# Window attention in float32: the logits turned as two row tiles of 49 rows, each into its own PSUM bank

### Which function is being tuned?

```python
q = (xw @ w_q).reshape(-1, N, NH, HS).transpose(0, 2, 1, 3) * scale      # N = 49, NH = 8, HS = 16
k = (xw @ w_k).reshape(-1, N, NH, HS).transpose(0, 2, 1, 3)
v = (xw @ w_v).reshape(-1, N, NH, HS).transpose(0, 2, 1, 3)
attn = jnp.einsum('bhnd,bhmd->bhnm', q, k)
attn = jax.nn.softmax(attn + bias[None], axis=-1)
o = jnp.einsum('bhnm,bhmd->bhnd', attn, v)
o = o.transpose(0, 2, 1, 3).reshape(-1, N, Cc)
o = o @ w_o + b_o
...
x = x + _L0_conv_ref(_ln_c(x), L0_conv_w_q, L0_conv_w_k, L0_conv_w_v, L0_conv_w_o, L0_conv_b_o, L0_conv_rel_bias)
t = _to_tokens(x)
t = t + _L0_ffn_ref(_ln_t(t), L0_ffn_W, L0_ffn_V, L0_ffn_gamma, L0_ffn_beta)
```

### What does the change do?

The eight transposes of a batch, each of 113 x 98 logits, become sixteen of 49 x 98: each window is turned by itself, on the row tile that begins at row 0 or 64, window 0 into bank 0 of `p_bank` and window 1 into bank 1. The order of the columns in `p_bank` and `pT` changes with it, and so does which window the score matmuls put in which half, so that the values and the ones find their columns. One wait for the copy of the denominators now stands ahead of all transposes; before, the first four waited for the copy of the product and the other four for that of the denominators.

```diff
@@ phase_a, TensorE, body
                         pe.wait_ge(shifted, b + 1)
+
+                        at_least(pe, evac["D"], b)
+                        pe.sem_inc(t_begun, 1)
                         for g in range(GP):
-                            at_least(pe, evac["D" if g else "av"], b)
                             for j in range(HP):
-                                mm = nc.tensor.transpose(p_bank[0:N2, g, 128 * j:128 * j + QR],
-                                                         lg[(d - 2) % 4][:, j, g, :], identity[0:QR, 0:QR])
+                                for i in range(2):
+                                    rows = slice(64 * i, 64 * i + N)
+                                    mm = nc.tensor.matmul(p_bank[0:N2, i, 64 * (HP * g + j):64 * (HP * g + j) + N],
+                                                          lg[(d - 2) % 4][rows, j, g, :], identity[rows, rows],
+                                                          is_transpose=True, start=True, stop=True,
+                                                          skip_group_check=True, tile_position=(64 * i, 0))
                         mm.then_inc(t_psum, 1)
...
-                                w = WB * d + 2 * g + i
+                                w = WB * d + GP * i + g
...
-                                col = ((w // 2 * HP + j) * 2 + w % 2) * N
+                                col = (w * HP + j) * N
...
-                                                  pT[d % 2][:, :].rearrange("p (g j e) -> p g j e", g=GP, j=HP)[:, :, j, :],
+                                                  pT[d % 2][:, :].rearrange("p (w j e) -> p w j e", w=WB, j=HP)[:, :, j, :],
```

More of the change, by code:

```diff
@@ L149, in phase_a @@
         shifted = sem("shifted")
+        t_begun = sem("t_begun")
         t_psum = sem("t_psum")
```

### What does the profiler show before the change?

One profiled execution on the slowest core, in us unless ns is written; L12 is line 12 of the kernel. 1 busy time (PEld: TensorE's weight loads), 2 busy tenths in 40 slices (PEclk: granted clock), 3 DMA queues, 4 the chain that ended last, 5 costly groups with the idle time before them and its releaser, 6 DMA issues. The chain is left out here.

```text
span 5515.2 us, 260286 instructions
## 1 busy us (share of the span) xinstructions
PE 5367.5 (97%) x103687; PEld 4263.6 (77%) x103687; DVE 4222.7 (77%) x8904; ACT 4087.8 (74%) x9010; POOL 3947.2 (72%) x2071
## 2 busy tenths in 40 slices
PE   7999999999999999999999999999999998899987
PEld 5777777777777777777777777777777776788776
DVE  6888888888888888888888888888888887233333
ACT  6777777777777777777777777777777775555554
POOL 5888888888888888888888888888888888000000
PEclk9999999999999999999999999999999999999999
DMA  4555555555555555555555555555555554999998
GB/s 118 160 160 158 158 161 157 157 162 156 157 162 157 158 161 157 159 158 158 161 156 156 163 156 158 160 158 159 157 156 163 157 156 134 373 415 415 401 370 322
DMA packets 544184, 1050.54 MB, mean 190 GB/s; under 512 B 99730, under 2 KB 301442, under 8 KB 544130
## 3 DMA queue, kind: packets, MB, share of 16 engines
q1 hardware_dynamic: 544130, 1049.79, 60.6%
HBM read 522.97 MB, written 314.70 MB: 152 GB/s over the span
## 5 line engine op out<-in xcount | busy, mean ns | idle before, releaser
L307 POOL TENSOR_TENSOR lg<-lg,mx 113x784 f32<-113x784 f32 x1024 | 1547.1, 1511 | 346.8 <-DVE mx L621 345.5
L615 DVE TENSOR_TENSOR lg<-s_bank,bias 113x784 f32<-113x784 f32 x1024 | 993.2, 970 | 585.0 <-PE s_bank L388 520.2
L472 ACT ACTIVATE pT<-p_bank 98x784 f32<-98x784 f32 x1024 | 844.3, 824 | 623.3 <-PE p_bank L372 593.3
L621 DVE TENSOR_REDUCE mx<-lg 113x16 f32<-113x784 f32 x1024 | 993.4, 970 | 56.9
L372 PE MATMUL p_bank<-identity,lg 113*98 113x113 f32 x8192 | 961.8, 260 | 3.7 <-ACT ou L484 2.5
L372 PEld LDWEIGHTS p_bank<-identity,lg 113*98 113x98 f32 x8192 | 839.7, 127 | 93.2 <-issue 55.8
L280 POOL TENSOR_TENSOR rs<-tok_var,minus_half 112x14 f32<-112x14 f32 x261 | 676.2, 2591 | 228.2 <-DVE tok_var L573 216.5
L295 POOL TENSOR_TENSOR acc<-acc,usq 112x896 f32<-112x896 f32 x256 | 744.3, 2908 | 0.0
L885 ACT ACTIVATE y<-bbank,c_col,a_col 128x256 f32<-128x256 f32 x816 | 460.3, 564 | 347.8 <-PE bbank L847 310.8
L954 DVE TENSOR_TENSOR yo<-bbank,xr 128x512 f32<-128x512 f32 x392 | 262.4, 689 | 524.5 <-DMA out<-yo 378.0
L388 PEld LDWEIGHTS s_bank<-kB,qT 32*49 32x49 f32 x32768 | 384.7, 118 | 358.0 <-issue 285.2
(11 more groups left out here) (107 smaller groups left out, 9378.4 us busy)
## 6 DMA issues: line engine op xcount, KB each, us to landing
xr<-x_rec SPq DMA_DIRECT2D x102, 2048.0 KB, 15.7
x_rec<-rec SPq DMA_DIRECT2D x256, 784.0 KB, 5.3
va<-vv SPq DMA_DIRECT2D x1024, 192.0 KB
xs<-in_x SPq DMA_DIRECT2D x256, 392.0 KB, 4.8
rec<-in_x SPq DMA_DIRECT2D x256, 392.0 KB
rden<-rden_rows SPq DMA_DIRECT2D x256, 392.0 KB
out<-yo SPq DMA_DIRECT2D x98, 1024.0 KB, 11.3
va<-vv SPq DMA_DIRECT2D x512, 8.0 KB
```

Source lines behind the costliest of these rows:

```text
L307: nc.gpsimd.tensor_tensor(lv, lv, mx[d % 2][:, :, None].to_broadcast([QR, NH * GP, N]), ALU.subtract).then_inc(shifted, 1)
L472: nc.scalar.activation(pT[d % 2][:, :].rearrange("p (w n) -> p w n", n=N), p_bank[0:N2, :, :].rearrange("p g (w n) -> p (g w) n", n=64)[:, ...
L615: nc.vector.tensor_tensor(lg[d][:, :, :, :], s_bank[0:QR, :, 0:GP * N2].rearrange("p j (g e) -> p j g e", g=GP), bias[:, :, None, :].to_br ...
L621: nc.vector.tensor_reduce(mx[d % 2][:, :], lg[d][:, :, :, :].rearrange("p j g (h m) -> p (j g h) m", m=N), AX_X, ALU.max).then_inc(max_rea ...
```

### What were the times without the change?

| | us |
|---|---|
| median of 3 runs | 5520.65 (5516.57 to 5521.81) |
| the profiled execution, its time | 5517.36 |
| its span | 5515.2 |
| TensorE (PE) busy | 5367.5 (97%) |
| VectorE (DVE) busy | 4222.7 (77%) |
| ScalarE (ACT) busy | 4087.8 (74%) |
| GpSimd (POOL) busy | 3947.2 (72%) |
| turning the logits, L372 PE, 8192 transposes | 961.8 |
| the exponential, L472 ACT, 1024 times | 844.3 (824 ns each) |
| copying the product with the values, L484 ACT, 1024 times | 348.4 (340 ns each) |

### Faster or slower?

Change in run time: -0.59%.

| | before | after |
|---|---|---|
| median, same chip | 5518.61 us (5501.26 to 5523.06) | 5484.51 us (5473.47 to 5493.43) |
| ratio, 95% interval | | 0.9941 [0.9923, 0.9958] |
| profiled execution, span | 5515.2 us | 5482.0 us |

What follows compares the result with a forecast made beforehand. The prediction took TensorE to bound the attention phase. Saving 0.26 to 0.39 us a batch, 270 to 400 us over 1024 batches, less about 40 us for waits, gave 5220 us, with a range of 5090 to 5400.

Steps and rivals of the forecast that it cites:

- TensorE sets the pace: Attention phase: TensorE is busy 3996 of 4000 us, so time taken off it comes off the kernel until another engine lacks slack.
- the two row tiles overlap: Logits' transposes: two row tiles run side by side as they write different banks; eight pairs at 47 ns take 0.38 us.
- the sum itself: Logits' transposes: 0.77 us falls to between 0.38 and 0.51, saving 0.26 to 0.39 us a batch, 270 to 400 us over 1024.
- The wait for the denominators' copy: Ahead of the logits' transposes: all now wait for this copy, which can cost a tenth of a microsecond behind turning x.
- the 40 us that the forecast took off: Whole kernel: about 40 us of the saving lost again to the denominators' wait and the other engines' uneven waits.
- The uneven waits for the other engines: Attention strips: GpSimd and VectorE at 85%, a floor near 15.4 us under the 18.06 us strip; a shorter strip exposes their waits.
- The way to the other side: Logits' transposes: row tiles do not overlap, sixteen at 60 ns take 0.96 us, giving 5720 us; slower by over 0.2% had 0.10.

### Why was the prediction wrong?

The main cause of the measured outcome: the sixteen small transposes are about as fast as hoped, but they put TensorE through two more changes of tiling in each batch (from matmuls on the full array to row tiles, and back), and these cost some 286 ns of the 366 ns that the transposes save.

**That TensorE sets the pace** was right. It was busy 3996 of 4000 us in the attention phase before; one more full transpose of 65 rows a batch made the kernel 39 us slower.

**That the two row tiles overlap** was right. After the change a group of sixteen is 0.59 us long with 0.21 us for the way of one through the array, so its sixteen starts lie over 0.38 us: 25 ns each, or 51 ns a pair, where a full transpose took 97 ns and the forecast had 47 ns for a pair, from the value matmuls. Eight pairs at that rate take 0.41 us, and 0.78 - 0.41 = 0.37 us a batch would have been 375 us.

**The step that failed is the sum itself**: it took the saving of a batch, 0.26 to 0.39 us, from the transposes' own time, and left the groups on both sides as they were. In the trace after,
- the full matmuls ahead of the transposes are 94 ns longer (0.73 to 0.82 us for the seven transposes of x);
- from the last small transpose to the next full matmul 139 ns pass instead of 25, 114 ns more, so that the sixteen hold TensorE 0.52 us and not 0.41;
- the groups of full matmuls behind are 55 to 89 ns longer, 78 on the mean, nearly all of it in their first matmul.

That is 286 ns a batch, 293 us in 1024. That a change of tiling does it is shown by a single row tile set among the eight full transposes of the kernel before: one transpose of 49 rows made it 5806.59 us, 286 us slower, while the same with 65 rows, which stays on the full array, made it 5559.9 us. The wait and the semaphore increment that came with the change cost nothing: put alone into the kernel before, they gave 5523.66 us against 5520.85. The Trainium skill states the rule (TensorEngine Tiling (Array Packing), Key Properties): changing the tiling mode, and not just the tile, drains TensorE; it gives no time. This case's traces agree that such a change costs time, with 94 and 114 ns at the two ends and 55 to 89 ns in the full matmuls behind.

**The trace of before could have told it.** In it the last of the seven transposes of xn started 189 ns ahead of the first score matmul, which stands on a tile, while the others stood 96 ns apart: 93 ns for the way into tiles. On the way out, the first transpose of x, behind the tiles of the denominators, started 151 ns ahead of the next one; the first of xn, behind full transposes, took 100 ns. The weight loads show the same changes. In the 4000 us they were busy 3138 us beside the matmuls' 3996, so most of them ran under other matmuls. The waits of before (total, times, longest) name the places where a load was held up for longer:

```profile
PEld s_bank L388 <- issue: 247.3, 443, 0.6
PEld h_bank L347 <- issue: 69.3, 222, 0.3
PEld h_bank L357 <- issue: 69.2, 222, 0.3
PEld p_bank L372 <- issue: 44.5, 221, 0.2
```

The scores, L388, are the first tiles behind full matmuls, and lines 347 and 357 the first full matmuls behind tiles. The load stood idle 0.56 us ahead of the scores, in the two steps of four in which the long matmuls of the q or k projection stand ahead, and 0.31 us at the full matmuls. At the transposes of the logits, L372, it was 0.2 us in the one step of four in which the q projection stands ahead. After the change that place has 0.56 us, like the scores:

```profile
PEld p_bank L377 <- issue: 124.5, 223, 0.6
```

The timelines of that step, before and after, show what changed there. Before, the first load began 0.33 us ahead of the first transpose, which started at 2011.38; after, load and transpose begin together:

```profile
2011.05 0.13 PEld L372 LDWEIGHTS p_bank<-identity,lg 113*98 113x98 f32 x1
...
2018.25 0.47 PEld L377 LDWEIGHTS p_bank<-identity,lg 49*98 49x98 f32 x16 [0.56 <-issue]
2018.26 0.59 PE L377 MATMUL p_bank<-identity,lg 49*98 49x49 f32 x16
```

In the other steps the loads idle for 0.13 to 0.14 us, too short for this list, but the way in costs 94 ns there all the same. The forecast took its rates from the groups of tiles alone. The way in is paid in the last full matmul ahead of such a group, and a part of the way out in the first one behind it, and neither is in those rates.

**The wait for the denominators' copy**, which was to cost up to a tenth of a microsecond and is one of the two losses behind the 40 us that the forecast took off, did not appear: the group ahead of the transposes is longer by the same 94 ns in all four steps, and with that wait and its increment alone the kernel before took 5523.66 us against 5520.85.

**The uneven waits for the other engines**, the second of those losses, did appear, in one place. One bank that VectorE must read out before the q projection comes free too late: TensorE waited 250 ns for it in each strip, where it was 98 before. The 152 ns more are 39 us in 256 strips. That this is the size of the 40 us is luck: the forecast, 300 us over 256 strips, meant it for a strip about 1.2 us shorter, and the strip became 0.17 us shorter. What the wait would be at the forecast's pace no run shows. VectorE is late there since the addition of the output bias, 1.88 us on the mean, stands ahead of the statistics, the biased logits and the maxima that come before that read. With that addition a step earlier the changed kernel took 5421.31 us instead of 5484.51, and TensorE's idle time in 4000 us went from 46 to 1 us.

The sum as it came out: 375 us saved in the transposes, less 293 us at the changes of tiling and 39 us for VectorE's bank, leaves 43 us, as the strips show (18.05 to 17.88 us); 34 us of it are in the measured times.

**The way to the other side**, sixteen transposes at 60 ns in tiles that do not overlap and 5720 us, did not come: they start 25 ns apart, and no run shows the 60 ns.

### What carries over to other kernels?

Count the changes of TensorE's tiling in a loop, not only the tiles: a tiled group between full-array groups pays at both ends and in its neighbour behind, here 0.25 us with a single tile among full transposes and 0.29 us in the changed kernel, so it must save more than that. It may instead stand next to a group of its own tiling; no run here tried that. Read the cost of a matmul group from its start to the next group's start, and look at the groups beside it too, since much of the loss appeared there. And where an engine that sets the pace becomes faster, follow the chain that frees its next buffer: one addition moved to a step in which VectorE had time gave 63 us in the changed kernel, almost twice what the change itself brought. The kernel before was not run with that move.

### What did the runs show of the hardware beyond that?

VectorE's addition of the output bias, the same instruction on the same 112 x 896 values, took 1.88 us on the mean where GpSimd worked on its own tensors at the same time, and 1.08 us a step earlier, where GpSimd began its subtraction only during it. The lines are the groups view of VectorE, after and with the addition moved (busy us, mean ns, idle before):

```profile
L637 DVE TENSOR_TENSOR rec<-rec,bo 112x896 f32<-112x896 f32 x224 | 421.1, 1880 | 0.0
```

```profile
L637 DVE TENSOR_TENSOR rec<-rec,bo 112x896 f32<-112x896 f32 x226 | 244.3, 1081 | 0.0
```

The timeline after, of GpSimd and VectorE, with the subtraction first:

```profile
2009.65 1.49 POOL L308 TENSOR_TENSOR lg<-lg,mx 113x784 f32<-113x784 f32 x1
...
2010.10 1.99 DVE L637 TENSOR_TENSOR rec<-rec,bo 112x896 f32<-112x896 f32 x1
```

And the timeline with the addition moved, where it comes ahead of the subtraction:

```profile
2012.45 2.59 POOL L281 TENSOR_TENSOR rs<-tok_var,minus_half 112x14 f32<-112x14 f32 x1 [0.90 <-DVE tok_var L580]
...
2014.65 1.08 DVE L637 TENSOR_TENSOR rec<-rec,bo 112x896 f32<-112x896 f32 x1
...
2015.01 2.08 POOL L308 TENSOR_TENSOR lg<-lg,mx 113x784 f32<-113x784 f32 x1
```

Of addition and subtraction, the one that began second was the slow one in both places: the addition took 1.99 us behind the subtraction's start and 1.08 ahead of it, the subtraction 1.49 and 2.08. That does not hold for all of GpSimd's work. In the second place its instruction for rs, 2.59 us long, had begun ahead of the addition and did not slow it. And in six places after the change the addition met only the last 0.04 us of the instruction for oT, then the one for acc (L296) began, and both were slow, 2.44 and 2.96 us on the mean. What decides which one is held up stays open. So the 63 us may come from the addition's place in the order, from its shorter time in other company, or from both; the two were not taken apart.
